# Retimed scan steps, and three batches of output projection, norm and routing moved into the expert loop

## The edit

In the scan, the block of silus runs at step 14 in place of 15, the products from the second half's convolution to the first delta move a step forward, y of the first half is taken at step 18 in place of 17 and gated at 21 in place of 19, and the first batch's sum into delta is done by VectorE in place of GpSimd. `project_and_route` keeps batch 0 alone. Batches 1 to 3 get eight stages each (two halves of: transposed attention, projection, transposed norm, logits), spread over the expert groups from 1, 17 and 33 on; ranking and weights are made per batch.

```diff
-            8: (("gate", 0, 0),), 9: (("gate", 0, 1),),
-            10: (("conv", 1, 0),), 11: (("conv", 1, 1),), 12: (("conv", 1, 2),), 13: (("conv", 1, 3),),
-            14: (("gate", 1, 0), ("gate", 1, 1)),
-            17: (("rows", 0),), 18: (("rows", 1),),
-            20: (("delta", 0, 0),), 21: (("delta", 0, 1),),
+            8: (("gate", 0, 0), ("gate", 0, 1)),
+            9: (("conv", 1, 0),), 10: (("conv", 1, 1),), 11: (("conv", 1, 2),), 12: (("conv", 1, 3),),
+            13: (("gate", 1, 0), ("gate", 1, 1)),
+            16: (("rows", 0),), 17: (("rows", 1),),
+            19: (("delta", 0, 0),), 20: (("delta", 0, 1),),
...
-        TURN, ROWS, EARLY = 1, 18, 4
+        TURN, ROWS, EARLY = 1, 17, 4
-        SILU_AT, SOFT_AT = (10, 15), (22, 24)
-        ADD_1, GATE_1, ADD_0, GATE_0 = 1, 2, 17, 19
-        SPLIT, DU_AT = (20, 21, 22), (24, 28)
+        SILU_AT, SOFT_AT = 14, (21, 24)
+        ADD_1, GATE_1, ADD_0, GATE_0 = 1, 2, 18, 21
+        SPLIT, DU_AT = (18, 19, 20), (25, 28)
...
                 between_scans(-1, False, True)
+                for h in range(NH2):
+                    dve.wait_ge(soft_ready, h + 1)
+                    nc.vector.tensor_tensor(delta[0][:, h, :], delta[0][:, h, :], soft[:, h, :], ALU.add).then_inc(delta_ready, 1)
...
 def project_and_route(nc, sem, xf, ident, halfneg, xn, ln2w, attn, w_o, w_gate, rT, logits):
+    FIRST = 1
-                for b in range(B):
+                for b in range(FIRST):
...
 def experts(...):
+        LATE = {1: 1, 2: 17, 3: 33}
+        STAGES = {0: "turned", 1: "turned", 2: "projected", 3: "projected", 8: "normed", 9: "normed", 10: "routed", 11: "routed"}
+        SQUARE_AT, SUM_AT, NORMED_AT, WEIGHTS_AT = 4, 5, 6, 12
+        RATIO_AT = (0,) + tuple(g0 + 2 + WEIGHTS_AT for g0 in LATE.values())
...
+                def late(g):      # TensorE
+                    b, stage, c, n = late_stage(g)
+                    bank = psX[:, n % 2]
+                    if n >= 2:
+                        pe.wait_ge(x_used, n - 1)
...
+                    for i in range(QT // NB):
+                        q = c * QT // NB + i
+                        if stage == "turned":
+                            last = nc.tensor.transpose(bank[:, i * P:(i + 1) * P], attn[:, b, q, :], ident[:])
+                        if stage == "projected":
+                            last = nc.tensor.matmul(bank[:, i * P:(i + 1) * P], aT[:, c, i * P:(i + 1) * P], w_o[:], start=True, stop=True)
+                        if stage == "normed":
+                            last = nc.tensor.transpose(bank[:, i * P:(i + 1) * P], xn[:, q, :], ident[:])
+                        if stage == "routed":
+                            last = nc.tensor.matmul(bank[:, i * E:(i + 1) * E], rT[:, b, q * P:(q + 1) * P], w_gate[:], start=True, stop=True)
                 for g in range(GROUPS):
                     up(g)
                     if g:
                         down(g - 1)
+                    late(g)
...
                 hidden(0)
-                two_largest()
+                two_largest(0)
                 hidden(1)
-                route_weights()
+                route_weights(0)
                 add(0)
                 for g in range(2, GROUPS):
                     hidden(g)
                     add(g - 1)
+                    late(g)       # VectorE: adds, squares, norm, ranking, weights
```

More of the change, by code:

```diff
@@ L131, in build @@
         project_and_route(nc, sem, xf, ident, halfneg, xn, ln2w, attn, w_o, w_gate, rT, logits)
-        experts(nc, sem, out, xs, xf, ssum, ssum2, rstd, cen, sqr, w1, w3, w2, rT, logits, bc, pool_rstd)
+        experts(nc, sem, out, xs, xf, ssum, ssum2, rstd, cen, sqr, w1, w3, w2, rT, logits, bc, pool_rstd, ident, halfneg, xn, ln2w, attn, w_o, w_gate)
 def scan_layer(nc, sem, io, xs, xf, ident, halfneg, ssum, ssum2, rstd, cen, sqr, xn, ln1w, ln2w, w_q, w_k, w_v, bc, early, stack_in, early_set):
@@ L410, in other_work @@
                         d = delta[nxt % 2][:, h, :]
-                        pool.wait_ge(soft_ready, nxt * NH2 + h + 1)
-                        nc.gpsimd.tensor_tensor(d, d, soft[:, h, :], ALU.add).then_inc(delta_ready, 1)
+                        if nxt:
+                            pool.wait_ge(soft_ready, nxt * NH2 + h + 1)
+                            nc.gpsimd.tensor_tensor(d, d, soft[:, h, :], ALU.add).then_inc(delta_ready, 1)
                         pool.wait_ge(delta_ready, nxt * NH2 + h + 1)
@@ L652, in functions @@
                 def functions(s, b):
-                    if b == 0 and s == SILU_AT[-1]:
+                    if b == 0 and s == SILU_AT:
                         act.wait_ge(bank_used, emptied)
@@ L658, in functions @@
                         nc.scalar.preload_act_table_set("natural_log_exp_and_others")
-                    if b and s == SILU_AT[-1]:
+                    if b and s == SILU_AT:
                         act.wait_ge(bank_used, emptied)
@@ L1397, in _ @@
             def _(pool):
-                for b in range(B):
+                for b in range(FIRST):
                     pool.wait_ge(var_ready, b + 1)
-                    if b >= 2:
-                        pool.wait_ge(r_ready, b - 1)
                     nc.gpsimd.tensor_tensor(root[:, b % 2], var[:, b % 2], halfneg[:], ALU.pow).then_inc(root_ready, 1)
@@ L1435, in _ @@
                 attention_transposed(0)
[L1436 to L1443, removed]
+                project(0)
+                for b in range(FIRST):
                     norm_transposed(b)
@@ L1453, in attention_copied @@
                     nc.scalar.activation(aT[:, b % 2], psAT[:], ACT.Copy).then_inc(aT_ready, 1)
-                for b in range(3):
+                for b in range(FIRST):
                     attention_copied(b)
-                for b in range(B):
-                    if b + 3 < B:
-                        attention_copied(b + 3)
+                for b in range(FIRST):
                     act.wait_ge(rT_done, b + 1)
@@ L1488, in logits_copied, with experts @@
                                           psRT[:, 0:QT * E]).then_inc(logits_ready, 1)
[L1490 to L1502, removed]
+                add_and_square(0)
+                normalise(0)
+                logits_copied(0)
+                dve.wait_ge(logits_ready, FIRST)
+def experts(nc, sem, out, xs, xf, ssum, ssum2, rstd, cen, sqr, w1, w3, w2, rT, logits, bc, pool_rstd, ident, halfneg, xn, ln2w, attn, w_o, w_gate):
     with ExitStack() as c3:
@@ L1528, in experts, with late_stage @@
         psD = pb("psD", [P, 2, BLK, DIM])
+        psX = pb("psX", [P, 2, HB])
+        aT = sb("late_aT", [P, NB, HB])
+        square = sb("late_square", [P, QT, DIM])
+        var = sb("late_var", [P, QT])
+        root = sb("late_root", [P, QT])
+        x_done = sem("c_x_done")
+        x_used = sem("c_x_used")
+        square_ready = sem("c_square_ready")
+        late_var_ready = sem("c_late_var_ready")
+        sum_ready = sem("c_sum_ready")
+        root_ready = sem("c_root_ready")
+        r_ready = sem("c_r_ready")
+        h_added = sem("c_h_added")
+        LATE = {1: 1, 2: 17, 3: 33}
+        STAGES = {0: "turned", 1: "turned", 2: "projected", 3: "projected", 8: "normed", 9: "normed", 10: "routed", 11: "routed"}
+        X_PER = len(STAGES)
+        SQUARE_AT, SUM_AT, NORMED_AT, WEIGHTS_AT = 4, 5, 6, 12
+        WEIGHED = tuple(slice(b * QT, (b + 1) * QT) for b in range(B))
+        RATIO_AT = (0,) + tuple(g0 + 2 + WEIGHTS_AT for g0 in LATE.values())
+        def late_stage(g):
+            for k, (b, g0) in enumerate(LATE.items()):
+                if g - g0 in STAGES:
+                    n = list(STAGES).index(g - g0)
+                    return b, STAGES[g - g0], n % 2, k * X_PER + n
         const = sem("c_const")
@@ L1558, in _, with late_root @@
                     nc.gpsimd.memset(back[:, e:e + 1], float(E - e)).then_inc(const, 1)
+                def late_root(k):
+                    pool.wait_ge(late_var_ready, k + 1)
+                    if k:
+                        pool.wait_ge(r_ready, k)
+                    nc.gpsimd.tensor_tensor(root[:], var[:], halfneg[:], ALU.pow).then_inc(root_ready, 1)
+                late_root(0)
                 for blk in range(NBLK):
                     pool_rstd(pool, blk + 1, BLK, var_ready, rstd_ready)
+                    if blk in (1, 3):
+                        late_root((blk + 1) // 2)
             @block.tensor
@@ L1584, in down @@
                     last.then_inc(down_done, 1)
+                def late(g):
+                    if late_stage(g) is None:
+                        return
+                    b, stage, c, n = late_stage(g)
[3 more added lines that the diff above has]
+                    if stage == "projected":
+                        pe.wait_ge(x_used, n - 1)
+                    if stage == "normed":
+                        pe.wait_ge(r_ready, n // X_PER + 1)
+                    if stage == "routed":
```

(90 more changed lines are left out.)

## The computation

```python
# block 1: selective scan on layernorm(x), 256 inner channels, 16 states
xx, res = split(x @ in_w.T); xx = silu(conv4(xx) + conv_b)
delta, B, C = split(xx @ xproj_w.T); delta = softplus(delta @ dt_w.T + dt_b)
state = exp(delta * A) * state + delta * B * xx        # over 1024 tokens
y = sum_n(state * C) + D * xx;  x = x + layernorm((y * silu(res)) @ out_w.T)
# block 2, on f = layernorm(x): attention and experts
h = f + softmax(q k' / sqrt(8)) v @ wo.T               # 16 heads, rmsnorm(f) first
r = rmsnorm(h); logits = r @ gate_w.T                  # 8 experts, the two largest weigh
h = h + sum_e we[e] * ((silu(r @ w1[e].T) * (r @ w3[e].T)) @ w2[e].T)
x = x + layernorm(h)
```

## Baseline

| what | us |
|---|---|
| median of 3 runs | 1843.92 |
| lowest and highest | 1843.87, 1844.59 |
| the profiled execution: its time, its span | 1842.95, 1841.2 |
| TensorE matmul busy | 1683.6 (91%) |
| VectorE busy | 1407.7 (76%) |
| ScalarE busy | 1035.5 (56%) |
| GpSimd busy | 519.8 (28%) |

### One profiled run, no edit

The page is one execution under the profiler, slowest core; times in us unless marked ns, Lnnn a source line. Parts: engine busy times, 40 slices in busy tenths (PEclk is TensorE's granted clock), DMA queues, the critical chain, the costliest instruction groups (busy, mean ns, idle before and its releaser), DMA issues. The chain is left out here.

```text
span 1841.2 us, 20632 instructions
## 1 busy us (share of the span) xinstructions
PE 1683.6 (91%) x7760; PEld 740.2 (40%) x7760; DVE 1407.7 (76%) x1990; ACT 1035.5 (56%) x1302; POOL 519.8 (28%) x292
## 2 busy tenths in 40 slices
PE   5888888988878788999999999999999789999997
PEld 3343443543433222333333333333332556666665
DVE  2779989889899778788888888888882435555555
ACT  3777677778657126666666666666668322222221
POOL 3657777877988542000000000000000100000000
PEclk9899999999999769999999999999999779999999
DMA  2000000100110224111111111111000000000000
GB/s 71 1 1 1 1 0 0 47 1 1 38 34 5 80 48 131 27 27 27 27 27 27 27 27 27 27 27 27 1 1 1 1 1 1 6 7 12 6 6 12
DMA packets 32363, 38.62 MB, mean 21 GB/s; under 512 B 7040, under 2 KB 19592, under 8 KB 32264
## 3 DMA queue, kind: packets, MB, share of 16 engines
q1 hardware_dynamic: 32264, 37.31, 8.9%
HBM read 26.94 MB, written 9.96 MB: 20 GB/s over the span
## 5 line engine op out<-in xcount | busy, mean ns | idle before, releaser
L1301 DVE TENSOR_REDUCE mpiece<-banks 128x1 f32<-128x512 f32 x1024 | 640.1, 682 | 96.9 <-PE banks L1139 93.9
L1267 ACT ACTIVATE probs<-psS 128x1024 f32<-128x1024 f32 x512 | 496.2, 1021 | 244.4 <-PE psS L1155 243.9
L459 POOL TENSOR_TENSOR state<-state,cbc 128x1024 f32<-128x1024 f32 x128 | 319.8, 2506 | 117.8 <-DVE state L873 91.9
L873 DVE TENSOR_TENSOR_SCAN state<-dA,psB 128x1024 f32<-128x1024 f32 x128 | 292.5, 2285 | 3.8
L1165 PE MATMUL banks<-probs,vq 128*32 128x512 f32 x2048 | 274.6, 607 | 0.0
L1139 PE MATMUL banks<-k_stack,q_stack 96*128 96x512 bf16 x768 | 267.1, 387 | 4.2 <-DVE mpiece L1301 3.8
L566 PE MATMUL psY<-state,ident 128*128 128x512 f32 x512 | 249.5, 611 | 9.7 <-POOL state L459 9.0
L1155 PE MATMUL psS<-q_stack,k_stack 128*128 128x512 bf16 x768 | 229.0, 381 | 7.0 <-DMA q_stack<-m_parts 6.3
L1600 ACT ACTIVATE gate<-psA 128x512 f32<-128x512 f32 x128 | 76.4, 597 | 255.7 <-PE psU L1572 255.6
L1081 POOL COPY vq<-v_all 128x256 f32<-128x256 f32 x16 | 6.4, 402 | 647.0 <-PE banks L1165 646.9
L1637 DVE TENSOR_TENSOR hT<-gate,psU 128x512 f32<-128x512 f32 x128 | 88.0, 688 | 120.5 <-ACT gate L1600 120.5
(11 more groups left out here) (209 smaller groups left out, 1750.4 us busy)
## 6 DMA issues: line engine op xcount, KB each, us to landing
q_stack<-scratch SPq DMA_DIRECT2D x108, 64.0 KB
k_stack<-scratch SPq DMA_DIRECT2D x108, 64.0 KB
scratch<-parts SPq DMA_DIRECT2D x36, 128.0 KB
early<-scratch SPq DMA_DIRECT2D x72, 64.0 KB
out<-xs SPq DMA_DIRECT2D x8, 256.0 KB, 2.3
scratch_v<-conv_w SPq DMA_DIRECT2D x6, 256.0 KB, 2.0
v_all<-scratch_v SPq DMA_DIRECT2D x3, 512.0 KB, 4.0
scratch<-attn SPq DMA_DIRECT2D x4, 256.0 KB
```

The source lines that it names most:

```text
L459: nc.gpsimd.tensor_tensor(state[:, j % STATES, :], state[:, j % STATES, :], cbc[:, j % CSLOTS, :], ALU.mult).then_inc(hc_ready, 1)
L873: nc.vector.tensor_tensor_scan(state[:, j % STATES, :], dA[:, j % SLOTS, :], psB[:, j % 2, :], 0.0, ALU.mult, ALU.add).then_inc(scans, 1)
L1267: nc.scalar.activation(probs[:, u % 2, pair, :], psS[:, pair, :], ACT.Exp, scale=SCALE).then_inc(exp_done, 1)
L1301: nc.vector.reduce_max(mpiece[:, i % 2, n:n + 1], next_slot(), AX).then_inc(slot_emptied, 1)
```

## Expected

The prediction took VectorE to set the scan's pace, and a four-engine chain with TensorE half empty to bound the gap between attention and experts. 1843.9 - 7 (scan) - 10 (experts) = about 1827 us, range 1816 to 1836.

## Timing with the edit

Change in run time: -0.4%.

The kernel after the change takes 1834.4 us in the median (1832.47 to 1836.92, five runs), before it 1843.87 us (1837.61 to 1844.59) in the same comparison. The ratio is 0.996, with an interval of 0.9945 to 0.9976: faster, by 7.4 us from the ratio and 9.5 from the medians. The forecast was 1827 us with a range of 1816 to 1836: the time lies in it, near its upper end, and the gain by the ratio is less than half of the 17 us forecast.

The account below looks back on a forecast made before the run.

Parts of the forecast that it names:

- the scan would give 7 us: In the scan, sooner silu block and later sums of y save about 3 us in the first batch, 2 in each of the next two.
- VectorE's waits for the sums of y: In the scan, ScalarE's silu block makes y's sums late; VectorE idles 8.94 us in the first batch, with six shorter waits.
- the experts' part would give 10 us: Between attention and experts and in the expert groups: 27 + 2 - 18 - 1 = 10 us net gain.
- the gap between attention and experts: From first transpose to first expert matmul, 46.9 us; with batch 0 alone estimated 20 us, removing 27 us.
- the first ranking: Ranking on a quarter of the rows should halve the 4.21 us hole behind it: 2 us gained.
- the stages moved into the experts: Experts keep TensorE full, so the 24 moved stages are paid in full: 5.98 us per batch, 17.9 for three.
- The 1 us for later rankings delaying a hidden product: In the expert groups, VectorE mostly has time; 1 us allowed for its ranking delaying a hidden product.
- The way in which it was said to end slower: Moved stages stall TensorE some 0.8 us each, 19 over 24, and scan's wait moves to decays: about 1853 us; slower 0.04.

## Review

### Why the prediction was wrong in size

**The main cause: one of the two parts gained about 13 us, and the other took a good part of it back.** With the experts' part alone the kernel took 1829.4 us, 0.9931 of before (0.9916 to 0.9946). With the scan's part alone it took 1848.3 us, 1.0033 of before (1.0021 to 1.0046). Both together took 1834.4, at 0.996 (0.9945 to 0.9976). The prediction had put a gain of 10 us on the first part and of 7 us on the second. That the time still lies in its range is luck: one part gave more than was forecast, and the other, by its ratio, cost 6 us.

**That the scan would give 7 us: this step failed.** The prediction took VectorE's waits for the sums of y, 8.94 us in the first batch, as time that a sooner silu block and later sums would in part turn into scan steps: 3 us in the first batch and 2 in each of the next two. It had allowed for the decays and for the rows product (TensorE's product that gives the next batch's delta, B and C), but for too little. The wait did shrink, from 30.4 to 8.9 us over the scan. While ScalarE runs its silus, however, it makes no decays and empties no C products; TensorE idles for 6.12 us and then runs the sums at half speed (3.62 us in place of 1.88). VectorE, let past the wait for y, met other waits in the first batch: 2.89 us for the decay, 5.39 for a B product behind the rows product, and 2.15 for the rows themselves. The last of these comes from the splits (VectorE's three operations that cut the rows into bf16 parts): the change moved them two steps forward and the rows product one. From the trace after, steps 13 to 28 of the first three batches gained 3.6 us, not 7. With the splits a step later, and the last of them two, so that none shares a step with the gate, these steps gained 7.7 us: the gain at the block was there to be had, but not with the splits where the change put them. A single pair of traces is good to some 2 us here: the scan of before, executed with the new experts, took 2.4 us more in these steps, and against it the two gains are 6.0 and 10.1 us. So the larger miss is not the size of this gain but the losses of the next paragraph. With the later sums alone, and no operations in each other's way, the scan steps took 530.9 us, between the 530.1 and 532.5 us of the two executions of the old scan: no gain that can be told from this scatter. The kernel took 1826.8 us, 0.9916 of before (0.9901 to 0.9931), which overlaps the interval of the experts' part alone.

**What the prediction put at nothing: the scan lost elsewhere what the block gained, and more.** Scan steps, counted from step 3 of the first batch to the last scan, took 7.5 us more after. Against the 3.6 us gained stand four losses, read from the two traces step by step:

- 3.7 us at steps 3 to 13 of the first three batches, where the convolution products now stand one step earlier and VectorE waits for B products behind them. All kernels with the table of products moved a step sooner show it, and those with the old table do not; no run undid it alone.
- 2.9 us in steps 17 to 31 of the last batch. It has no silu block, so the later sums only made TensorE wait 3.58 us for VectorE, and the gate took 2.09 us in place of 1.20. With the old steps in that batch alone these 2.9 us came back, and the kernel took 1829.0 us.
- 2.7 us from step 28 of the third batch to step 3 of the last, where a gate of VectorE (y times silu of res) took 4.04 us because GpSimd was still at work. With the same table this gate took between 1.20 and 4.04 us, so this loss is not there in every kernel.
- 1.8 us from step 28 of the first batch to step 3 of the second, whose cause was not tried. Among the kernels with the sooner table it lies between 0.0 and 3.4 us.

Together 3.7 + 2.9 + 2.7 + 1.8 - 3.6 = 7.5 us.

**The mechanism that was missing: VectorE and GpSimd in each other's way.** A cast, split or gate of VectorE, with its tensors in SBUF, that runs into a GpSimd product of a state ends only behind that product, the cast 0.55 us behind it: a cast went from 0.66 to 2.85 us, a split from 1.22 to 3.26, a gate from 1.20 to 4.04. The trace shows it as a longer operation, not as a wait, so it is in no row of the waits. In the kernel before, where each gate and each split has a step to itself, none of them is longer than 1.23 us; but a centring of a norm, also with two inputs in SBUF, already took 2.71 us in place of 1.20 once, where GpSimd ran three products without a pause. The Trainium skill's page "SBUF — State Buffer", section "Who interferes with whom", states the rule: a VectorE instruction with two SBUF inputs contends with a GpSimd instruction that reads SBUF; one in a two-port mode contends with GpSimd too, and there whichever issues first keeps the shared ports for its whole length while the other is blocked. The traces agree, in both directions: behind a gate that started first, GpSimd's product took 3.19 us in place of 2.36. VectorE's product with an operand in PSUM stayed between 1.21 and 1.23 us throughout.

This is also the main reason why half of the scan's change is worse than all of it. With the new experts and the products and silu block a step sooner, but the sums where they were, the kernel took 1840.8 us, with the later sums alone 1838.9, because gate and split then fell into one step. With the gate moved two steps on and nothing else changed, these kernels took 1836.0 and 1826.8 us, so the first still stands 1.6 us above the 1834.4 of both. The same happened where the splits of the kernel after were put a step later to spare VectorE a 6.4 us wait: 1836.0 us with the last split in the gate's step, 1829.6 us with it a step further.

**That the experts' part would give 10 us: right in its mechanism, too small in its terms.** The forecast was 27 us from the gap between attention and experts, 2 from the first ranking, less 18 for the stages moved into the experts and 1 for their rankings. The trace gives 16.4 us between the end of attention and the end of the kernel. With this part alone it gives 14.2: there the gap took 20.4 us and not 18.8, and its 16 matmuls of the projection took 3.66 us at a granted clock of 0.54, where in the kernel after they took 2.05 at 1.00. The gap shrank by 28.1 us (46.9 to 18.8) where 27 was expected. The 24 moved stages were paid in full, as predicted: the first two lie in a stretch that became shorter, the other 22 cost 16.1 us or 0.73 each, against 17.9 / 24 = 0.75. The term that was most mis-sized is the first ranking: put at 2 us, it gave over 4.4, as the hole behind it shrank from 4.21 to 1.53 us and, with the shorter hole, TensorE kept its full speed: the two matmuls behind it took 1.12 us, not 2.07. The 1 us for later rankings delaying a hidden product did not show: over all 64 groups TensorE sat idle 2.6 us ahead of the experts' first products, 1.5 of them in the hole behind the first ranking and 0.8 at the start.

**The way in which it was said to end slower** had two halves. That the moved stages stall TensorE by 0.8 us each did not come about: TensorE had no idle time ahead of them. That the scan's wait only moves, to the decays, is in the main what happened, and to the B products and the rows besides: the waits for y fell by 21.5 us, and VectorE's other waits rose by 25.7.

### What to carry to other kernels

A wait that ends last is worth only the distance to the next one: before a step is moved, list what else the same engine withholds at that place, and check the stretches where there is nothing to absorb (here the last batch). Where VectorE and GpSimd work side by side, look at the longest duration of each operation beside its median, since a collision shows there and not among the waits, and do not put two SBUF operations of VectorE behind each other; a step of its own is no full cure, as a gate alone in its step still took 2.09 and 4.04 us where GpSimd was late. Work moved from a half empty stage into a full one was paid in full here (0.73 us a stage), and what it bought was the shorter chain that it left.

### What was not expected of the hardware

- The collision came from back-to-back operations: a gate starts in time, GpSimd's product starts 0.23 us later, and the cast or split behind the gate pays (0.66 to 2.85 us, 1.22 to 3.26).
- TensorE's speed after a wait is part of the wait's price. Behind 6.12 us of idling, in the kernel before and after alike, the sums took 3.62 us where they take 1.88 elsewhere. The granted clock was then 0.50 of full, the lower of its two levels; in the kernel before:

```profile
134.00:138.00 4.00, 4.00 (x6) 1.63 (x6) 0.00 (x0) 3.31 (x5) 2.35 (x1) 0.50 0.00 0
```

  (window, its length, busy time and instructions of PE, PEld, DVE, ACT and POOL, granted clock, DMA share, GB/s).
- The same scan in two kernels (before, and before's scan with the new experts) differed by 4.2 us at its last step between two profiled executions: 1.8 us by step 3 of the first batch, 2.4 us later, where one sum of the states ran at half speed. Step times inside one trace are steadier than that and repeat from kernel to kernel mostly to 0.02 us, which is why the losses are read step by step.
